# Splitting weight group 3 by transfers, clamp and sine at units 11 and 16, and a head shared by three engines

## The chip, the cores and the metric

The kernel runs on all 8 cores of one Trainium2 chip. Each core computes one eighth of the tokens (512 of 4096) with the full set of weights, and the cores do not exchange data. The metric is the device time in microseconds of the slowest core.

A core has five engines that run their own instruction streams in order and meet at semaphores: TensorE (PE in the profile, with PEld for weight loads), VectorE (DVE), ScalarE (ACT), GpSimd (POOL) and SyncE (SP). SP and GpSimd issue the transfers of this kernel: SP's go to the queue q1 (hardware_dynamic), GpSimd's all to the queue q0 (software_dynamic).

## The reference

A layer norm, and on its output a linear recurrent unit (a diagonal complex recurrence over time) and a mixture of experts with 64 small experts and a shared one; the three are added to the input.

```python
xn = _layernorm(x, axis=-1)                                   # (x - mean) / sqrt(var + eps)
x = x + _L0_attn_ref(xn, ...) + _L0_ffn_ref(xn, ...)

# recurrence: h_t = lambda * h_(t-1) + B x_t, out = real(C h) + x * D_skip
# experts:
rw = _route(x, gate_w, gate_bias)                             # top 8 of 64, in the best 4 of 8 groups
_mlp = lambda x, gw, uw, dw: jax.nn.silu(x @ gw.T) * (x @ uw.T) @ dw.T
expert_out = jax.vmap(lambda gw_, uw_, dw_: _mlp(x, gw_, uw_, dw_))(Wg, Wu, Wd)
routed = jnp.einsum('eth,te->th', expert_out, rw)
out = routed + _mlp(x, Sg, Su, Sd)
```

## The kernel before

**Units.** All experts are computed for all tokens. The hidden rows of the experts are packed 128 to a *unit*: units 0 and 1 belong to the shared expert, units 2 to 45 to the routed ones, in 11 groups of four (group i holds units 2+4i to 5+4i). A unit has a gate and an up product (weights x tokens, 128x512 each), then silu(gate) * up * routing weight on ScalarE and VectorE, then a down product that is summed in the bank p_y over all units. TensorE takes the units in order; a unit's down product trails its gate by 4 to 7 units (`DOWN_TRAIL`).

**Splitting.** Products are made in float32r in three passes: high part x high part, low x high, high x low (`three_passes`, L1009 to L1011). So each weight block (`group`, kind: gate, up, down; block number 3 x group + kind) and each unit's hidden values need a high part and a low part. For the units' hidden values ScalarE casts the high part (`hi`, L663) and GpSimd (or, for some units, VectorE) subtracts it from the value to get the low part (`lo`, L523). The down products of units 0 to 5 are not split (`full_down`, L1065).

**Two ways to split the weights.** Groups 0 to 3 come as raw float32 through SP; then ScalarE casts a block (`block_hi`, L621) and GpSimd subtracts (`block_lo`, L478). Block 0's low part is made by VectorE (L803). From group 4 on (`SUMMED_GROUPS`) no raw copy is kept: GpSimd issues a transfer that casts the group into w_hi (`high_part`, L485), ScalarE writes its negative into w_lo (`negate`, L639), and GpSimd issues a second transfer that adds the raw group to it (`low_part`, L490). The texts call these high(i) and low(i). The slots, that is the units in the engines' loops at which these steps stand, are the tables `SLOT_OF`, `HIGH_SLOT`, `NEGATE_SLOT` and `LOW_SLOT`.

**Order around the change.** GpSimd's stream begins with constants, the two rstd (L448, a power), shared_lo (L500, the low part of the shared expert's weights), then low parts of blocks, `rates` (four small instructions for the recurrence), the `pre_product` of units 0 to 4 (L507), `powers`, `lru_lo` (L494), and then its loop over units 5 to 44, in which per unit low_part, high_part, the unit's `lo`, a block's low part and a step of the recurrence (`between`) follow each other. ScalarE's loop runs over the units with silu (L651), hi of an earlier unit, a block's cast, negate, and a step of the recurrence (`recurrence`); VectorE's with up (L812), product (L827) and, for some units, the low part. VectorE's `turned`, GpSimd's `clamp` and ScalarE's `sine` and `cosine` make the tables of the recurrence.

**The head.** x is read token by token in four blocks of 128 tokens (two transfers of two blocks). VectorE takes mean and variance, GpSimd the power -1/2, VectorE normalises the four blocks (L791), TensorE turns each (L1001) into p_x, VectorE copies it to x_T (L796), ScalarE casts x_hi (L626) and shared_hi (L629), VectorE makes x_lo (L799). TensorE runs some matmuls on zeros (`warm`), then the routing logits from x_T (L1107), then unit 0 from x_hi and shared_hi (L1121), shared_lo (L1125) and x_lo (L1128), unit 1, and the first routed unit with blocks 0 and 1 (`first_routed`, L1047 and L1052).

Of the kernel before, what the change touches and what calls it, by code (L numbers as in the profile page):

```python
# [24 lines left out]
P = 128  # L25
# [30 lines left out]
def build(nc, x_tok, x_feat, small, shared_down, lru_mats, routed, out):  # L56
# [27 lines left out]
    SUMMED_GROUPS = range(4, GROUPS)  # L84
    W_RING = 5
    RAW_RING = 4
# [4 lines left out]
    with ctx:  # L91
# [11 lines left out]
        x_norm = sb("x_norm", [P, SUB, D])  # L103
        x_res = sb("x_res", [P, T])
# [22 lines left out]
        var_eps, rstd, minus_half = (sb(s, [P, SUB]) for s in ("var_eps", "rstd", "minus_half"))  # L127
# [34 lines left out]
        def part(k):  # L162
# [45 lines left out]
        stats_ready, mean_ready, var_eps_ready, rstd_ready, norm_ready = (  # L208
            sem(f"{s}_ready") for s in ("stats", "mean", "var_eps", "rstd", "norm"))
        x_turned, x_T_ready, x_hi_ready, x_lo_ready = (  # L210
            sem(s) for s in ("x_turned", "x_T_ready", "x_hi_ready", "x_lo_ready"))
# [76 lines left out]
        SLOT_OF = {9: 7, 10: 8, 5: 9, 8: 10, 11: 11}  # L288
        HIGH_SLOT = {5: 4, 9: 5} | {GU * i - 12: i for i in SUMMED_GROUPS[2:]}
        NEGATE_SLOT = {12: 4} | {GU * i - 6: i for i in SUMMED_GROUPS[1:]}  # L290
        LOW_SLOT = {10: 4} | {GU * i - 7: i for i in SUMMED_GROUPS[1:]}
# [139 lines left out]
        def _(pool):  # L431
# [43 lines left out]
            def block_lo(b):  # L475
                wait_block_hi(pool, b)
                wait_part_free(pool, b)
                pool.tensor_tensor(block_part(b, 1), raw_block(b), block_part(b, 0).bitcast(F32),  # L478
                                   ALU.subtract).then_inc(w_lo_ready, 1)
# [18 lines left out]
            pool.wait_ge(norm_ready, SUB)  # L498
# [19 lines left out]
            powers()  # L518
            lru_lo()
# [78 lines left out]
            between = {10: gamma, 15: clamp, 18: re_cos, 20: im_sin, 22: im_cos, 23: re_sin, 24: in_re, 26: in_im,  # L598
# [15 lines left out]
        def _(act):  # L614
# [112 lines left out]
            recurrence = {6: weight_out, 8: angle, 9: turns, 10: whole_turns, 23: decay_table, 18: sine, 19: cosine,  # L727
# [29 lines left out]
        def _(dve):  # L757
# [30 lines left out]
            for s in range(SUB):  # L788
                if s % (SUB // 2) == 0:
# [414 lines left out]
```

## Time and profile before

| | us |
|---|---|
| median of 3 runs (lowest, highest) | 114.67 (114.44 to 115.14) |
| the profiled execution's own time | 114.67 |
| its span, first to last instruction, slowest core (core 5) | 112.9 |
| spans of the 8 cores | 111.9 to 112.9 |

| engine | busy, us (share of the span) |
|---|---|
| TensorE, matmul | 107.9 (96%) |
| VectorE | 86.2 (76%) |
| GpSimd | 84.4 (75%) |
| ScalarE | 75.1 (67%) |

The rows further below are of core 5. Times count from the span's start. A row of the timeline gives start, duration, engine, line, operation, out<-in, shape and how many were merged (x4); in brackets stands how long the engine was idle before it and what ended that idle time. Instructions overlap a little with the next of the same engine, so the distance between two starts, not the duration, says how fast an engine goes through its stream.

### The profile page before, as it was taken

Reading aid. Unit: us, or ns where it says so; the run is one execution under the profiler, and the core shown is the slowest. Engines: PE = TensorE matmul, PEld = TensorE weight load, DVE = VectorE, ACT = ScalarE, POOL = GpSimd, SP = SyncE. Lnnn points to the kernel's source line nnn. Section 1 sums busy time; section 2 is a strip of 40 time slices with the busy share of each in tenths; the row PEclk is TensorE's granted clock in tenths of the full one; section 3 lists DMA queues with packets and bytes.
Section 4 is the critical chain, followed back from the end, with each engine's and each line's share of the span. In section 5 each row is a group of like instructions: output and inputs, shape, how many; then the busy total and the mean of one; then the engine's idle time right before and its main releaser. Section 6 shows DMA issues by size and latency. Waiting matters only on the chain.

```text
span 112.9 us, 1540 instructions; the slowest of 8 cores (111.9 to 112.9 us)
## 1 busy us (share of the span) xinstructions
PE 107.9 (96%) x461; PEld 82.1 (73%) x461; DVE 86.2 (76%) x179; ACT 75.1 (67%) x131; POOL 84.4 (75%) x90
## 2 busy tenths in 40 slices
PE   5899999999999999999899999999999999999990
PEld 2277788466688687788688888887788888888890
DVE  0689994999499747582896986999596796776991
ACT  4059999399588588559978694694684845563520
POOL 4437799999724999987699899879999977444400
PEclk9999999999999999999999999999999999999999
DMA  2999991000862680999997989778971930000002
GB/s 86 123 324 290 332 314 65 0 0 6 277 187 94 100 179 8 255 170 185 277 208 168 246 168 253 150 157 168 248 145 17 192 72 0 0 0 0 0 6 93
DMA packets 4040, 15.69 MB, mean 139 GB/s; under 512 B 448, under 2 KB 1216, under 8 KB 4032
## 3 DMA queue, kind: packets, MB, share of 16 engines
q0 software_dynamic: 2016, 11.01, 44.3%
q1 hardware_dynamic: 2016, 4.58, 14.1%
q8 instruction: 4, 0.07, 0.2%
q14 instruction: 4, 0.03, 0.1%
HBM read 15.33 MB, written 0.26 MB: 138 GB/s over the span
## 4 chain that ended last, share of the span: by engine, by line
PE 72%; DMA 8%; POOL 8%; ACT 6%; DVE 2%; issue 2%; ACTq 0%
PE p_u L1011 7%; PE p_u L1009 7%; PE p_u L1010 7%; PE p_g L1009 7%; PE p_g L1011 6%; PE p_g L1010 6%; DMA w_hi<-routed 6%; PE p_y L1010 6%; PE p_y L1009 6%; PE p_y L1011 5%; PE p_y L1065 5%; POOL hid_lo L523 3%; DMA x_in<-x_tok 2%; POOL w_lo L478 2%; PE p_s L1011 2%
## 5 line engine op out<-in xcount | busy, mean ns | idle before, releaser
L523 POOL TENSOR_TENSOR hid_lo<-hid,hid_hi 128x512 fp32r<-128x512 f32 x22 | 31.7, 1472 | 9.1 <-ACT hid_hi L663 9.0
L651 ACT ACTIVATE p_g<-p_g 128x512 f32<-128x512 f32 x34 | 19.9, 586 | 21.5 <-PE p_g L1011 21.4
L812 DVE TENSOR_TENSOR up_w<-p_u,weight_T 128x512 f32<-128x512 f32 x41 | 28.0, 683 | 6.9 <-PE p_u L1011 5.3
L1009 PE MATMUL p_u<-x_hi,w_hi 128*128 128x512 f32 x43 | 17.1, 398 | 0.0
L1011 PE MATMUL p_u<-x_lo,w_hi 128*128 128x512 f32 x43 | 17.1, 397 | 0.0
L1010 PE MATMUL p_u<-x_hi,w_lo 128*128 128x512 f32 x43 | 17.0, 395 | 0.0
L921 DVE TENSOR_TENSOR hid_lo<-p_g,hid_hi 128x512 fp32r<-128x512 f32 x13 | 9.0, 690 | 9.9 <-ACT hid_hi L663 9.9
L1009 PE MATMUL p_g<-x_hi,w_hi 128*128 128x512 f32 x36 | 15.7, 437 | 0.4 <-DVE hid_lo L921 0.4
L663 ACT CAST hid_hi<-hid 128x512 fp32r<-128x512 f32 x26 | 15.8, 612 | 0.0
L1009 PE MATMUL p_y<-hid_hi,w_hi 128*128 128x512 f32 x38 | 15.2, 399 | 0.0
L1010 PE MATMUL p_y<-hid_hi,w_lo 128*128 128x512 f32 x38 | 15.1, 396 | 0.0
L1011 PE MATMUL p_y<-hid_lo,w_hi 128*128 128x512 f32 x38 | 14.9, 392 | 0.0
L1011 PE MATMUL p_g<-x_lo,w_hi 128*128 128x512 f32 x36 | 14.3, 396 | 0.0
L1010 PE MATMUL p_g<-x_hi,w_lo 128*128 128x512 f32 x36 | 14.2, 396 | 0.0
L827 DVE TENSOR_TENSOR hid<-p_g,up_w 128x512 f32<-128x512 f32 x20 | 13.8, 688 | 0.6
L478 POOL TENSOR_TENSOR w_lo<-raw_w,w_hi 128x512 fp32r<-128x512 f32 x10 | 12.8, 1293 | 1.1 <-ACT w_hi L621 1.1
L639 ACT ACTIVATE w_lo<-w_hi 128x1536 fp32r<-128x1536 f32 x7 | 10.5, 1494 | 2.4 <-DMA w_hi<-routed 2.4
L490 POOL DMA_DIRECT2D w_lo<-routed x7 | 6.7, 951 | 4.4 <-ACT w_lo L639 4.4
L1009 PEld LDWEIGHTS p_g<-x_hi,w_hi 128*128 128x128 f32 x36 | 6.8, 188 | 3.9 <-issue 1.5
L1011 PEld LDWEIGHTS p_u<-x_lo,w_hi 128*128 128x128 f32 x43 | 8.1, 189 | 2.0
L1010 PEld LDWEIGHTS p_u<-x_hi,w_lo 128*128 128x128 f32 x43 | 8.1, 188 | 2.0
L1009 PEld LDWEIGHTS p_u<-x_hi,w_hi 128*128 128x128 f32 x43 | 8.1, 188 | 1.9
(186 smaller groups left out, 209.6 us busy)
## 6 DMA issues: line engine op xcount, KB each, us to landing
w_hi<-routed POOLq DMA_DIRECT2D x7, 768.0 KB, 6.7
w_lo<-routed POOLq DMA_DIRECT2D x7, 768.0 KB, 9.1
raw_w<-routed SPq DMA_DIRECT2D x3, 768.0 KB, 10.1
raw_w<-routed SPq DMA_DIRECT2D x3, 256.0 KB, 5.7
x_in<-x_tok SPq DMA_DIRECT2D x2, 128.0 KB, 2.7
raw_lru<-lru_mats SPq DMA_DIRECT2D x1, 256.0 KB, 8.0
x_res<-x_feat SPq DMA_DIRECT2D x1, 256.0 KB, 11.6
y_feat<-early_up SPq DMA_DIRECT2D x2, 128.0 KB, 1.7
```

The costliest lines, as they stand in the source:

```text
L478: pool.tensor_tensor(block_part(b, 1), raw_block(b), block_part(b, 0).bitcast(F32), ALU.subtract).then_inc(w_lo_ready, 1)
L490: pool.dma_start(group_parts(i, 1), group_source(i), accum_op=ALU.add).then_inc(low_summed[i], 16)
L523: pool.tensor_tensor(hid_parts[1][:, u % RING, :], hid[:, u % RING, :], hid_parts[0][:, u % RING, :].bitcast(F32), ALU.subtract).then_inc( ...
L639: act.activation(group_parts(i, 1), group_parts(i, 0).bitcast(F32), ACT.Copy, scale=-1.0).then_inc(negated, 1)
L651: act.activation(early_silus[u][0:rows(u), :] if u < EARLY else gate, gate, ACT.Silu).then_inc(silu_ready, 1)
L663: act.copy(hid_parts[0][:, u % RING, :], hid_place(u)).then_inc(hi_ready, 1)
L812: dve.tensor_tensor(up_w[:, u % UP_RING, :], banks[UP_BANK[u]][:, :], weight_T[:, :], ALU.mult).then_inc(up_ready, 1)
L827: dve.tensor_tensor(hid_place(u), banks[GATE_BANK[u]][:, :], up_w[:, u % UP_RING, :], ALU.mult).then_inc(hid_ready, 1)
L921: dve.tensor_tensor(hid_parts[1][:, u % RING, :], hid_place(u), hid_parts[0][:, u % RING, :].bitcast(F32), ALU.subtract).then_inc(lo_dve, 1)
L1009: pe.matmul(out_, w_hi, m_hi, start=start, stop=False)
L1010: pe.matmul(out_, w_lo, m_hi, start=False, stop=False)
L1011: return pe.matmul(out_, w_hi, m_lo, start=False, stop=stop)
```

## The change

Group 3 joins the groups that are split by transfers: its raw copy through SP, the three casts on ScalarE and the three subtractions on GpSimd go; a high part is issued from GpSimd ahead of the pre-products, a negation stands at unit 7 on ScalarE, a low part is issued from GpSimd behind `powers`. The ring of raw groups shrinks to 3, and blocks 5 and 8 take the slots 7 and 9. Clamp goes from slot 15 to 11, sine and cosine from 18 and 19 to 16 and 17. In the head ScalarE normalises the odd blocks (negative mean, centring, scaling, one instruction each) and copies the first half of x_T, VectorE does the even blocks and the second half; the first variance stands ahead of the second half's statistics; GpSimd makes block 0's low part, `rates` stands behind the low part of block 4, and one warm matmul is left of three behind the turns.

```diff
-    SUMMED_GROUPS = range(4, GROUPS)
+    SUMMED_GROUPS = range(3, GROUPS)
-    RAW_RING = 4
+    RAW_RING = 3
...
-        SLOT_OF = {9: 7, 10: 8, 5: 9, 8: 10, 11: 11}
-        HIGH_SLOT = {5: 4, 9: 5} | {GU * i - 12: i for i in SUMMED_GROUPS[2:]}
-        NEGATE_SLOT = {12: 4} | {GU * i - 6: i for i in SUMMED_GROUPS[1:]}
-        LOW_SLOT = {10: 4} | {GU * i - 7: i for i in SUMMED_GROUPS[1:]}
+        SLOT_OF = {5: 7, 8: 9}
+        HIGH_SLOT = {5: 4, 9: 5} | {GU * i - 12: i for i in SUMMED_GROUPS[3:]}
+        NEGATE_SLOT = {7: 3, 12: 4} | {GU * i - 6: i for i in SUMMED_GROUPS[2:]}
+        LOW_SLOT = {10: 4} | {GU * i - 7: i for i in SUMMED_GROUPS[2:]}
...
-            for b in HEAD_BLOCKS[1:4]:
+            for b in HEAD_BLOCKS[:4]:
                 block_lo(b)
-                if b == 1:
-                    rates()
+            rates()
+            high_part(3)
             for u in range(EARLY - 1):
                 pre_product(u)
...
             powers()
+            low_part(3)
             lru_lo()
...
-            between = {10: gamma, 15: clamp, 18: re_cos, 20: im_sin, 22: im_cos, 23: re_sin, 24: in_re, 26: in_im,
+            between = {10: gamma, 11: clamp, 18: re_cos, 20: im_sin, 22: im_cos, 23: re_sin, 24: in_re, 26: in_im,
...
             for h in range(2):
-
-                act.wait_ge(x_T_ready, h + 1)
+                act.wait_ge(mean_ready, h + 1)
+                act.activation(minus_mean[:, h:h + 1], mv[:, 2 * h + 1, 0:1], ACT.Copy, scale=-1.0).then_inc(
+                    minus_mean_ready, 1)
+                act.wait_ge(x_loaded[h], 16)
+                act.wait_ge(minus_mean_ready, h + 1)
+                act.activation(centred[:, h, :], x_in[:, 2 * h + 1, :], ACT.Identity,
+                               bias=minus_mean[:, h:h + 1]).then_inc(centred_ready, 1)
+                act.wait_ge(rstd_ready, h + 1)
+                act.wait_ge(centred_ready, h + 1)
+                act.activation(x_norm[:, 2 * h + 1, :], centred[:, h, :], ACT.Copy,
+                               scale=rstd[:, 2 * h + 1:2 * h + 2]).then_inc(odd_norm_ready, 1)
+            act.wait_ge(x_turned, 1)
+            act.copy(x_T[:, half(0)], p_x[0][:, 0:HALF_T]).then_inc(first_x_T_ready, 1)
+            for h in range(2):
+                if h == 1:
+                    act.wait_ge(second_x_T_ready, 1)
                 act.copy(x_hi[:, half(h)], p_x[h][:, 0:HALF_T]).then_inc(x_hi_ready, 1)
...
-            recurrence = {6: weight_out, 8: angle, 9: turns, 10: whole_turns, 23: decay_table, 18: sine, 19: cosine,
+            recurrence = {6: weight_out, 8: angle, 9: turns, 10: whole_turns, 23: decay_table, 16: sine, 17: cosine,
...
             means(0)
+            variances(0)
             dve.wait_ge(x_loaded[1], 16)
-            statistics(SUB // 2)
-            variances(0)
-            for s in range(SUB // 2 + 1, SUB):
+            for s in range(SUB // 2, SUB):
                 last = statistics(s)
             last.then_inc(stats_ready, 1)
             means(1)
             variances(1)
-            for s in range(SUB):
-                if s % (SUB // 2) == 0:
-                    dve.wait_ge(rstd_ready, s // (SUB // 2) + 1)
+            for h in range(2):
+                s = 2 * h
+                dve.wait_ge(rstd_ready, h + 1)
                 dve.tensor_scalar(x_norm[:, s, :], x_in[:, s, :], mv[:, s, 0:1], rstd[:, s:s + 1],
-                                  ALU.subtract, ALU.mult).then_inc(norm_ready, 1)
-            for h in range(2):
-
-                dve.wait_ge(x_turned, h + 1)
-                dve.tensor_copy(x_T[:, half(h)], p_x[h][:, 0:HALF_T]).then_inc(x_T_ready, 1)
+                                  ALU.subtract, ALU.mult).then_inc(even_norm_ready, 1)
+            dve.wait_ge(x_turned, 2)
+            dve.tensor_copy(x_T[:, half(1)], p_x[1][:, 0:HALF_T]).then_inc(second_x_T_ready, 1)
...
-            wait_block_hi(dve, 0)
-            dve.tensor_tensor(block_part(0, 1), raw_block(0), block_part(0, 0).bitcast(F32),
-                              ALU.subtract).then_inc(first_lo_ready, 1)
...
-            warm(3)
+            warm(1)
```

The order of the instructions on GpSimd, at two places. First the stream from shared_lo to the first pre-product (w_lo is a block's low part, cols the rates, hid<-hid,early_up a pre-product), of the kernel before:

```order
L500 TENSOR_TENSOR shared_lo<-small_in,shared_hi 128x368 [waits shared_hi_ready,norm_ready]
L478 TENSOR_TENSOR w_lo<-raw_w,w_hi 128x512 [waits w_hi_ready]
L455 TENSOR_TENSOR cols<-cols,small_in 128x2 [waits small_loaded]
L458 TENSOR_SCALAR cols<-cols 128x1 [waits rates_step]
L459 TENSOR_SCALAR cols<-cols 128x1
L460 TENSOR_SCALAR cols<-cols 128x1
L478 TENSOR_TENSOR w_lo<-raw_w,w_hi 128x512 [waits w_hi_ready] x2
L507 TENSOR_TENSOR hid<-hid,early_up 128x512 [waits early_ready,silu_ready]
```

The same place in the changed kernel:

```order
L504 TENSOR_TENSOR shared_lo<-small_in,shared_hi 128x368 [waits shared_hi_ready,even_norm_ready]
L482 TENSOR_TENSOR w_lo<-raw_w,w_hi 128x512 [waits w_hi_ready] x4
L459 TENSOR_TENSOR cols<-cols,small_in 128x2 [waits small_loaded]
L462 TENSOR_SCALAR cols<-cols 128x1 [waits rates_step]
L463 TENSOR_SCALAR cols<-cols 128x1
L464 TENSOR_SCALAR cols<-cols 128x1
L489 DMA w_hi<-routed 128x1536
L511 TENSOR_TENSOR hid<-hid,early_up 128x512 [waits early_ready,silu_ready]
```

Four blocks follow each other, the rates have moved behind them, and the issue of high(3) stands between them and the pre-products.

Then the stream from pre-product 4 to the low part of unit 10 (the first hid_lo), of the kernel before; the DMA rows for w_hi are high(4) and high(5), the one for w_lo is low(4):

```order
L507 TENSOR_TENSOR hid<-hid,early_up 128x512 [waits early_ready,silu_ready]
L464 TENSOR_TENSOR cols<-cols 128x2 [waits rates_step]
L494 TENSOR_TENSOR lru_w_lo<-raw_lru,lru_w_hi 128x512 [waits lru_hi_ready]
L485 DMA w_hi<-routed 128x1536
L478 TENSOR_TENSOR w_lo<-raw_w,w_hi 128x512 [waits w_hi_ready] x2
L485 DMA w_hi<-routed 128x1536 [waits y_done]
L478 TENSOR_TENSOR w_lo<-raw_w,w_hi 128x512 [waits w_hi_ready]
L490 DMA w_lo<-routed 128x1536 [waits negated]
L523 TENSOR_TENSOR hid_lo<-hid,hid_hi 128x512 [waits hi_ready]
L478 TENSOR_TENSOR w_lo<-raw_w,w_hi 128x512 [waits w_hi_ready]
```

The same place in the changed kernel; the first DMA row for w_lo is low(3), the second low(4):

```order
L511 TENSOR_TENSOR hid<-hid,early_up 128x512 [waits early_ready,silu_ready]
L468 TENSOR_TENSOR cols<-cols 128x2 [waits rates_step]
L494 DMA w_lo<-routed 128x1536 [waits negated]
L498 TENSOR_TENSOR lru_w_lo<-raw_lru,lru_w_hi 128x512 [waits lru_hi_ready]
L489 DMA w_hi<-routed 128x1536
L482 TENSOR_TENSOR w_lo<-raw_w,w_hi 128x512 [waits w_hi_ready]
L489 DMA w_hi<-routed 128x1536 [waits y_done]
L482 TENSOR_TENSOR w_lo<-raw_w,w_hi 128x512 [waits w_hi_ready]
L494 DMA w_lo<-routed 128x1536 [waits negated]
L528 TENSOR_TENSOR hid_lo<-hid,hid_hi 128x512 [waits hi_ready]
```

Low(3) now stands ahead of lru_lo and of high(4), two block low parts of group 3 are gone, and block 8's has moved ahead of low(4) and of unit 10's low part.

On ScalarE, from the copy of the first drive (unit 11) to the silu of unit 14, in the changed kernel (L658 is the negation of group 4, which stands at unit 12 as before):

```order
L664 COPY lru<-p_s 128x512 [waits drive_ready]
L670 ACTIVATE p_g<-p_g 128x512 [waits g_ready]
L682 CAST hid_hi<-hid 128x512 [waits hid_ready]
L658 ACTIVATE w_lo<-w_hi 128x1536 [waits high_loaded4]
L670 ACTIVATE p_g<-p_g 128x512 [waits g_ready]
L682 CAST hid_hi<-hid 128x512 [waits hid_ready]
L670 ACTIVATE p_g<-p_g 128x512 [waits g_ready]
```

In the kernel before, the same rows stand there with one more, the cast of block 11 behind the copy of the drive.

## Rows read from the trace of the kernel before

**Rows 1.** Page, head and part 1: busy us, share of the span, instructions.
```profile
span 112.9 us, 1540 instructions; the slowest of 8 cores (111.9 to 112.9 us)
...
PE 107.9 (96%) x461; PEld 82.1 (73%) x461; DVE 86.2 (76%) x179; ACT 75.1 (67%) x131; POOL 84.4 (75%) x90
```

**Rows 2.** Chain of waits in order of time: start us, us, what.
```profile
37.98 1.26 POOL w_lo L478
...
42.86 6.42 DMA w_hi<-routed
```

**Rows 3.** Timeline, TensorE: down passes of units 9 and 10, gate of unit 22.
```profile
38.88 0.39 PE L1011 MATMUL p_y<-hid_lo,w_hi 128*128 128x512 f32 x1
39.30 0.50 PE L1009 MATMUL p_y<-hid_hi,w_hi 128*128 128x512 f32 x1
...
54.70 0.47 PE L1009 MATMUL p_g<-x_hi,w_hi 128*128 128x512 f32 x1 [0.37 <-DVE hid_lo L921]
```

**Rows 4.** Timelines of ScalarE (first row) and GpSimd, 33 to 38 us.
```profile
33.64 1.49 ACT L639 ACTIVATE w_lo<-w_hi 128x1536 fp32r<-128x1536 f32 x1
...
35.44 0.92 POOL L490 DMA_DIRECT2D w_lo<-routed  x1 [3.74 <-ACT w_lo L639]
36.24 1.74 POOL L523 TENSOR_TENSOR hid_lo<-hid,hid_hi 128x512 fp32r<-128x512 f32 x1
```

**Rows 5.** Timeline of all engines, 5 to 9 us: the head.
```profile
5.27 1.27 DVE L791 TENSOR_SCALAR x_norm<-x_in,mv,rstd 128x128 f32<-128x128 f32 x4 [0.16 <-POOL rstd L448]
...
6.91 0.37 ACT L626 CAST x_hi<-p_g 128x256 fp32r<-128x256 f32 x1 [4.90 <-DVE x_T L796]
...
7.18 0.50 ACT L629 CAST shared_hi<-small_in 128x368 fp32r<-128x368 f32 x1
...
7.83 0.98 POOL L500 TENSOR_TENSOR shared_lo<-small_in,shared_hi 128x368 fp32r<-128x368 f32 x1 [1.92 <-ACT shared_hi L629]
...
8.86 0.50 PE L1125 MATMUL p_g<-x_hi,shared_lo 128*128 128x512 f32 x1
```

**Rows 6.** Timeline, GpSimd, 10 to 27 us: rates, block 4, pre-product 4, lru_lo, high(4).
```profile
10.67 0.69 POOL L455 TENSOR_TENSOR cols<-cols,small_in 128x2 f32<-128x2 f32 x1
...
11.94 0.21 POOL L460 TENSOR_SCALAR cols<-cols 128x1 f32<-128x1 f32 x1
...
13.93 1.30 POOL L478 TENSOR_TENSOR w_lo<-raw_w,w_hi 128x512 fp32r<-128x512 f32 x1 [0.31 <-ACT w_hi L621]
...
22.65 1.30 POOL L507 TENSOR_TENSOR hid<-hid,early_up 128x512 f32<-128x512 f32 x1
...
24.59 1.29 POOL L494 TENSOR_TENSOR lru_w_lo<-raw_lru,lru_w_hi 128x512 fp32r<-128x512 f32 x1
25.82 0.78 POOL L485 DMA_DIRECT2D w_hi<-routed  x1
```

**Rows 7.** By tile, landings: high(4), low(4), low(4) on core 3, low(5), high(7).
```profile
DMA to landing us min/median/max: 5.9/5.9/5.9
...
DMA to landing us min/median/max: 7.5/7.5/7.5
...
DMA to landing us min/median/max: 6.6/6.6/6.6
...
L490 POOL DMA_DIRECT2D w_lo<-routed x1: 939/939/939, 44.8 to 44.8; - x1
...
DMA to landing us min/median/max: 8.6/8.6/8.6
...
L485 POOL DMA_DIRECT2D w_hi<-routed x1: 904/904/904, 49.5 to 49.5; - x1
...
DMA to landing us min/median/max: 8.0/8.0/8.0
```

**Rows 8.** Timelines of ScalarE (silu of unit 11) and VectorE (up of unit 11).
```profile
30.21 0.58 ACT L651 ACTIVATE p_g<-p_g 128x512 f32<-128x512 f32 x1 [1.19 <-PE p_g L1011]
...
31.01 0.69 DVE L812 TENSOR_TENSOR up_w<-p_u,weight_T 128x512 f32<-128x512 f32 x1 [1.53 <-PE p_u L1011]
```

More of the change, by code:

```diff
@@ L103, in build @@
         x_norm = sb("x_norm", [P, SUB, D])
+        centred = sb("centred", [P, 2, D])
         x_res = sb("x_res", [P, T])
@@ L126, in build @@
         mv = sb("mv", [P, SUB, 2])
-        var_eps, rstd, minus_half = (sb(s, [P, SUB]) for s in ("var_eps", "rstd", "minus_half"))
+        var_eps, rstd, minus_half, minus_mean = (
+            sb(s, [P, SUB]) for s in ("var_eps", "rstd", "minus_half", "minus_mean"))
         sums = sb("sums", [P, SUB])
@@ L207, in build @@
             sem(s) for s in ("consts_ready", "ident_ready", "zeros_ready", "filled"))
[L208 to L211, printed above, removed]
+        stats_ready, mean_ready, var_eps_ready, minus_mean_ready, rstd_ready = (
+            sem(f"{s}_ready") for s in ("stats", "mean", "var_eps", "minus_mean", "rstd"))
+        centred_ready, even_norm_ready, odd_norm_ready = (
+            sem(f"{s}_ready") for s in ("centred", "even_norm", "odd_norm"))
+        x_turned, first_x_T_ready, second_x_T_ready, x_hi_ready, x_lo_ready = (
+            sem(s) for s in ("x_turned", "first_x_T_ready", "second_x_T_ready", "x_hi_ready", "x_lo_ready"))
         logits_ready, scores_ready, weight_turned, weight_T_ready = (
@@ L478, in block_lo @@
                 pool.tensor_tensor(block_part(b, 1), raw_block(b), block_part(b, 0).bitcast(F32),
[L479 removed]
+                                   ALU.subtract).then_inc(first_lo_ready if b == 0 else w_lo_ready, 1)
             def high_part(i):
@@ L495, in lru_lo @@
                                    ALU.subtract).then_inc(lru_lo_ready, 1)
-            pool.wait_ge(norm_ready, SUB)
+            pool.wait_ge(even_norm_ready, 2)
             pool.wait_ge(shared_hi_ready, 1)
@@ L946, in carry @@
             def carry():
+                dve.wait_ge(first_x_T_ready, 1)
                 dve.wait_ge(res_loaded, 16)
@@ L998, in _ @@
             for s in range(SUB):
-                pe.wait_ge(norm_ready, s + 1)
+                pe.wait_ge((even_norm_ready, odd_norm_ready)[s % 2], s // 2 + 1)
                 h, c = divmod(s, SUB // 2)
@@ L1104, in logits @@
             def logits(h):
-                pe.wait_ge(x_T_ready, h + 1)
+                pe.wait_ge((first_x_T_ready, second_x_T_ready)[h], 1)
                 for s in range(SUB)[subs(h)]:
```

## The prediction

> **What bounds the kernel now.** I read the page first, then the chain of waits, then the timelines engine by engine. The page's first lines [rows 1] give the span, 112.9 us, and TensorE busy for 107.9 us of it with 461 matmuls, 0.23 us each. So TensorE is the bound nearly everywhere. A change can win only before TensorE's stream starts, in the few places where the stream breaks, and behind its end; it loses where it breaks the stream anew. The profiled execution's own time is 114.67 us, the 112.9 us of the slowest core and 1.8 us around it, and it is the median of the three runs shown.
>
> In the chain of waits the reader is to look for pieces that are not TensorE [rows 2]: the low part of a weight block on GpSimd ending at 39.24, and the transfer w_hi of group 6 landing at 49.28. TensorE's timeline shows what they cost [rows 3]. The pass at 39.30 starts 0.42 us after the one before where 0.23 is usual, and lasts 0.50 where the usual is 0.40: 0.29 us lost. The pass at 54.70 has 0.37 us idle ahead and 0.07 too much in itself: 0.44 lost. The cause of the first is read on ScalarE and GpSimd [rows 4]: GpSimd stands 3.74 us for the negation of group 4 (33.64 to 35.13), issues the low part's transfer at 35.44, makes unit 10's low part (36.24 to 37.98), and only then the block that TensorE wants. Mark this pattern: unit 10's low part is done 2.85 us after the negation ends.
>
> At the start [rows 5] ScalarE has nothing to do for 4.90 us while VectorE normalises four blocks (5.27 to 6.54) and copies. Then come x_hi, shared_hi (7.18 to 7.68) and on GpSimd shared_lo (7.83 to 8.81), and TensorE's first pass that needs shared_lo starts at 8.86. Shared_lo is the join; from there the stream runs.
>
> **The change part by part.**
>
> Head. VectorE keeps two normalisations; ScalarE does the other two in three instructions each and then copies the first half of x_T ahead of x_hi. No row shows ScalarE on 128x128 or 128x1. Nearest are 128x256 at 0.37 and 128x368 at 0.50, following one another after 0.27 and 0.40 [rows 5]. I take 0.25 for the small ones and 0.4 for those with a scale or bias column. VectorE now computes the first variance ahead of the second half's statistics, so the second rstd comes about 0.15 later, near 6.05. ScalarE's last odd block then starts at 6.15, the x_T copy at 6.45, x_hi at 6.72, shared_hi at 6.98: shared_lo and the stream come 0.2 us sooner. Bounds: at 0.50 for each small instruction shared_hi comes 0.45 later, at 0.1 it comes 0.3 sooner. I take the gain of 0.2, since 128x128 holds half of the 0.37 row's elements. The two warm matmuls less are hidden, as shared_lo ends last.
>
> Block 0's low part moves from VectorE to GpSimd, at the 1.30 of its neighbours [rows 6]. Shared_lo, block 0 and block 1 together end 3.5 us after shared_lo starts (0.95, 1.25, 1.30). TensorE wants block 1 twelve passes behind its first shared_lo pass, 1.03 + 12 x 0.23 = 3.8. Hidden, with 0.3 to spare; what is late beyond that, TensorE loses one for one.
>
> Group 3. ScalarE loses three casts and GpSimd three low parts (1.3 each) in units 7 to 11. That removes what queued ahead of the block wanted at 39.30, so the 0.29 goes. What comes in stands earlier in GpSimd's queue. In before it runs without a pause from block 4's low part (13.93) to the issue of group 4's high part (25.82), 11.89 us [rows 6]. Block 4 starts at 13.7 now (its cast follows the head). Behind it are added: rates, formerly inside a pause (10.67 to 12.15, 1.48); the issue of group 3's high part (0.80, from 25.82 to the next instruction); and the issue of its low part (0.80, 35.44 to 36.24 in [rows 4]). So high(4) is issued at 13.7 + 11.9 + 3.1 = 28.65 instead of 25.82, and low(3), 0.80 + 1.23 ahead of it (lru_lo starts 1.23 before 25.82), at 26.6.
>
> High(3) leaves at 16.4 and lands near 22.3 (5.9 alone, [rows 7]); ScalarE waits for it at unit 7 and negates until 23.8, so unit 8's silu comes a good microsecond late. That is hidden: ScalarE is idle 1.19 before 30.21 [rows 8], and VectorE comes to that silu only behind pre-product 4's unit (26.0, below) and two further instructions of 0.7, after 27. Pre-product 4 moves from 22.65 to 24.7 and holds VectorE until 26.0; VectorE's 1.53 of idle time before 31.01 [rows 8] takes this up. Were it later by more than that, unit 11 and TensorE behind it would be late by the rest. Lru_lo ends at 28.65, ahead of the drive, which follows unit 11's up-projection (the one VectorE takes at 31.01). On SP's queue 768 KB go and x_res moves up; nobody waits for it before unit 44.
>
> What is not hidden is high(4). It is issued while low(3) is under way on GpSimd's one queue. Low(4), alone on it, took 7.5 us on this core and 6.6 on core 3. Low(5), issued at 44.8, landed 8.6 later at 53.4, and high(7), issued at 49.5 in its wake, landed 8.0 later at 57.5, 4.1 behind it [rows 7]; alone a high part took 5.9. So the queue works one transfer after the other. Low(3) lands at 26.6 + 7.5 = 34.1. For high(4) behind it I take 2.9: less than 4.1, as it has stood in the queue longer than high(7) did; ends 0 and 4.1. It lands at 37.0.
>
> ScalarE reaches this negation near 33.4 and now stands there for 3.6 us; queued behind are silu 13, hi 10 and all that follows, and GpSimd waits at low(4). Negation 1.52 and the 2.85 of [rows 4] put unit 10's low part at 37.0 + 4.37 = 41.4. TensorE would take that part where the block ended in before: a low part ready at 38.95 costs nothing (39.24 less 0.29), less the head's 0.2 is 38.75. Stall: landing - 34.4 = **2.6 us**.
>
> Clamp and sine earlier. The chain to 54.70 is high(6) landing at 49.28, its negation, sine and abs, and a cast. With sine and cosine at 16 and 17 the ScalarE part behind that negation is about a microsecond shorter, and high(6) is issued only about 1 us later while TensorE is 2 us later. The 0.44 goes. Bounds 0 to 0.44.
>
> Sum: 114.67 - 0.2 - 0.29 - 0.44 + 2.6 = **116.3 us**.
>
> A rule that would make it otherwise: the Trainium skill, "DMA: Bandwidth & Descriptors", section "Anatomy of one DMA — SWDGE (gpsimd) path", fits one such transfer as 2.0 us plus bytes over 436 GB/s; for 768 KB that is an estimate of 3.8 us. High(4) would land at 32.5, before ScalarE asks, the stall would be nil and the sum 113.7. The rows of this case, 5.9 alone and 8.0 behind another, are longer.
>
> **The rivals.**
> A, the forecast: in turn, with core 5's durations; 115.6 (landing 36.3) to 117.5 (38.2).
> B, in turn but quicker. Core 3's 6.6 and the same 2.9 put the landing at 36.1, the stall at 1.7, the time at 115.4; with 2.0 behind low(3), 114.5. For it: half the cores may be like core 3. Against: the slowest core counts.
> C, no stall, not slower than before: high(4) moves beside low(3) at its own 5.9 and lands at 34.55, or GpSimd's queue runs ahead of my count. It decides at a landing of 34.4. Time 113.7 to 113.9, to 113.3 with a better head. This is also the result of the page's fit. Against it stands high(7).
> D, ScalarE's small instructions cost 0.5 and the head loses 0.45 instead of gaining 0.2: 0.65 on top, 117.0 with A's stall.
> That the head change does nothing (ScalarE now being the late one) lies inside A's spread: 0.2.
>
> **How the numbers follow.** A 0.50, B 0.20, C 0.25, D 0.05. The time is A's. About 1% is what a measurement of this kernel can tell from no change: 113.5 and 115.8. Faster by over 1%: the lower third of C, 0.08. Slower: nine tenths of A and all of D, 0.50. Within 1%: 0.42. The range 113.7 to 117.5 leaves out C's lower part (0.1) and the top (0.05); A's own is 115.6 to 117.5.
>
> **What would show it.** Head: ScalarE's shared_hi starting near 7.0 against 7.18 (counted from x_in's landing), shared_lo still the join. Group 3: low(3) issued at 26.6, high(4) at 28.65 and landing about 3 us after low(3). Stall: ScalarE idle some 3.6 us before the negation at unit 12, waiting for w_hi<-routed; TensorE idle about 2.6 us between the down passes of units 9 and 10, released by GpSimd's hid_lo; none at 39.3 for w_lo and none before unit 22. If high(4) lands before 34.4 the forecast is wrong and C holds; if TensorE waits elsewhere, at the first blocks or at unit 8, a margin above was mis-sized.

## The result, and the profile after

The changed kernel is slower: a median of 118.53 us over six runs, beside 115.08 us for the kernel before on the same chip. The ratio is **1.030, with a 95% interval from 1.025 to 1.035**. The forecast was 116.3 us in a range of 113.7 to 117.5; the result lies above it. (The ratio rests on the two runs that count as fast, 117.92 and 119.14 us; three others, 117.62 to 119.21 us, count as slow because the fall of the clock described below struck more cores of one die than of the other, and one, 124.5 us, was disturbed besides.)

| | before | after |
|---|---|---|
| profiled execution, us | 114.67 | 117.62 |
| span of its slowest core, us | 112.9 (core 5) | 115.8 (core 4) |
| TensorE busy, us | 107.9 | 108.6 |

First the page after, which answers to [rows 1]; its third line here is the granted TensorE clock in 40 slices.

```profile
span 115.8 us, 1541 instructions; the slowest of 8 cores (112.9 to 115.8 us)
...
PE 108.6 (94%) x459; PEld 83.3 (72%) x459; DVE 87.3 (75%) x175; ACT 77.3 (67%) x136; POOL 82.9 (72%) x90
...
PEclk9999999999999985999999999999999999999999
```

Two slices stand out, the 8 and the 5 between 40 and 46 us; the same row of the page before is nines throughout. The view by core (span, mean granted clock) shows that not every core has them:

```profile
core 3: 115.5 us, clock 0.985
core 4: 115.8 us, clock 0.985
core 5: 112.9 us, clock 1.000
core 6: 113.1 us, clock 1.000
core 7: 113.8 us, clock 1.000
```

Cores 0 to 4 end at 115.5 to 115.8, cores 5 to 7 at 112.9 to 113.8. The timeline of TensorE on core 4 at the down passes of units 9 and 10, where [rows 3] had 0.29 us of loss (start, duration, then idle time and its releaser):

```profile
38.36 0.40 PE L1024 MATMUL p_y<-hid_lo,w_hi 128*128 128x512 f32 x1
41.73 0.47 PE L1022 MATMUL p_y<-hid_hi,w_hi 128*128 128x512 f32 x1 [2.97 <-POOL hid_lo L528]
...
42.53 0.63 PE L1022 MATMUL p_g<-x_hi,w_hi 128*128 128x512 f32 x1
42.95 0.63 PE L1023 MATMUL p_g<-x_hi,w_lo 128*128 128x512 f32 x1
...
45.51 0.56 PE L1023 MATMUL p_g<-x_hi,w_lo 128*128 128x512 f32 x1
45.91 0.40 PE L1024 MATMUL p_g<-x_lo,w_hi 128*128 128x512 f32 x1
```

There are two losses one behind the other. First the forecast wait: 2.97 us idle, 3.2 us from end to end less the usual 0.23. Then, from 42.53 to 45.51, eight passes start 0.43 us apart and not 0.23: the clock is at its lower level (1.2 in place of 2.4 GHz). Up to 45.91 that costs 1.6 us. The windows of the same core, whose column ahead of the DMA share is the granted clock, say the same:

```profile
36.00:38.50 2.50, 2.50 (x12) 1.90 (x11) 1.49 (x3) 0.92 (x1) 0.00 (x0) 1.00 0.59 206
38.50:42.00 3.50, 0.53 (x3) 0.30 (x2) 1.98 (x3) 3.50 (x7) 2.55 (x4) 1.00 0.01 4
42.00:46.00 4.00, 4.00 (x12) 3.13 (x11) 0.57 (x1) 2.08 (x3) 3.64 (x6) 0.57 0.93 177
```

TensorE stands (0.53 us busy of 3.5), and the clock falls to 0.57 in the stretch behind it. On core 5, where the wait is 1.53 us, the next passes keep their 0.23:

```profile
40.31 0.47 PE L1022 MATMUL p_y<-hid_hi,w_hi 128*128 128x512 f32 x1 [1.53 <-POOL hid_lo L528]
...
41.08 0.40 PE L1022 MATMUL p_g<-x_hi,w_hi 128*128 128x512 f32 x1
41.31 0.40 PE L1023 MATMUL p_g<-x_hi,w_lo 128*128 128x512 f32 x1
```

All eight cores, with the stall as the distance between the ends of the two down passes less 0.23:

| core | 0 | 1 | 2 | 3 | 4 | 5 | 6 | 7 |
|---|---|---|---|---|---|---|---|---|
| stall, us | 3.19 | 3.43 | 3.10 | 2.60 | 3.21 | 1.77 | 2.04 | 2.33 |
| clock fell | yes | yes | yes | yes | yes | no | no | no |

What came ahead of the wait, on ScalarE and GpSimd of core 4, answers to [rows 4]:

```profile
37.58 1.49 ACT L658 ACTIVATE w_lo<-w_hi 128x1536 fp32r<-128x1536 f32 x1 [4.59 <-DMA w_hi<-routed]
...
39.37 0.91 POOL L494 DMA_DIRECT2D w_lo<-routed  x1 [6.84 <-ACT w_lo L658]
40.18 1.40 POOL L528 TENSOR_TENSOR hid_lo<-hid,hid_hi 128x512 fp32r<-128x512 f32 x1
```

And GpSimd's issues with their landings, high(3), low(3) and high(4), which answer to [rows 6, 7]:

```profile
16.40 0.78 POOL L489 DMA_DIRECT2D w_hi<-routed  x1
...
DMA to landing us min/median/max: 5.2/5.2/5.2
...
26.60 0.93 POOL L494 DMA_DIRECT2D w_lo<-routed  x1
...
DMA to landing us min/median/max: 7.4/7.4/7.4
...
28.50 0.88 POOL L489 DMA_DIRECT2D w_hi<-routed  x1
...
DMA to landing us min/median/max: 9.1/9.1/9.1
```

High(4) lands at 28.5 + 9.1 = 37.6. ScalarE stands 4.59 us for it, GpSimd 6.84 us for ScalarE, TensorE 2.97 us for GpSimd. The head answers to [rows 5]:

```profile
6.97 0.51 ACT L648 CAST shared_hi<-small_in 128x368 fp32r<-128x368 f32 x1
...
7.63 0.98 POOL L504 TENSOR_TENSOR shared_lo<-small_in,shared_hi 128x368 fp32r<-128x368 f32 x1 [1.66 <-ACT shared_hi L648]
...
8.66 0.50 PE L1138 MATMUL p_g<-x_hi,shared_lo 128*128 128x512 f32 x1
```

### The profile page after: what moved, and what is told of

It reads as the page before. It is cut to its first block, busy times and chain, and to the rows that moved or that the text cites. A ratio compares the mean times of both kernels' runs of the same rounds, so it can differ in the third digit from the quotient of the medians.

```text
span 115.8 us, 1541 instructions; the slowest of 8 cores (112.9 to 115.8 us)
## 1 busy us (share of the span) xinstructions
PE 108.6 (94%) x459; PEld 83.3 (72%) x459; DVE 87.3 (75%) x175; ACT 77.3 (67%) x136; POOL 82.9 (72%) x90
## 4 chain that ended last, share of the span: by engine, by line
PE 62%; POOL 13%; ACT 10%; DMA 10%; issue 1%; DVE 1%; ACTq 0%; POOLq 0%
DMA w_hi<-routed 8%; PE p_y L1022 7%; PE p_y L1024 7%; PE p_y L1023 7%; PE p_u L1022 6%; PE p_u L1024 6%; PE p_u L1023 6%; PE p_g L1022 6%; PE p_g L1023 6%; PE p_g L1024 5%; POOL hid L511 5%; POOL w_lo L482 2%; DMA x_in<-x_tok 2%; ACT hid L670 2%; PE p_s L1022 2%; PE p_s L1023 2%
## 5 line engine op out<-in xcount | busy, mean ns | idle before, releaser
L528 POOL TENSOR_TENSOR hid_lo<-hid,hid_hi 128x512 fp32r<-128x512 f32 x22 | 29.8, 1359 | 8.6 <-ACT hid_hi L682 8.5
L658 ACT ACTIVATE w_lo<-w_hi 128x1536 fp32r<-128x1536 f32 x8 | 11.9, 1492 | 5.9 <-DMA w_hi<-routed 5.9
L494 POOL DMA_DIRECT2D w_lo<-routed x8 | 7.3, 908 | 7.4 <-ACT w_lo L658 7.3
L482 POOL TENSOR_TENSOR w_lo<-raw_w,w_hi 128x512 fp32r<-128x512 f32 x8 | 10.8, 1363 | 1.3 <-ACT w_hi L626 1.3
L1022 PEld LDWEIGHTS p_y<-hid_hi,w_hi 128*128 128x128 f32 x38 | 7.2, 188 | 4.8 <-issue 3.4
```

What stands on the lines that cost most here:

```text
L494: pool.dma_start(group_parts(i, 1), group_source(i), accum_op=ALU.add).then_inc(low_summed[i], 16)
L528: pool.tensor_tensor(hid_parts[1][:, u % RING, :], hid[:, u % RING, :], hid_parts[0][:, u % RING, :].bitcast(F32), ALU.subtract).then_inc( ...
L658: act.activation(group_parts(i, 1), group_parts(i, 0).bitcast(F32), ACT.Copy, scale=-1.0).then_inc(negated, 1)
L1022: pe.matmul(out_, w_hi, m_hi, start=start, stop=False)
```

## The experiments

Theory after the result: high(4), behind low(3) in GpSimd's queue, makes TensorE wait, and the wait brings the clock down, a second loss. Rivals: the time is lost elsewhere (head, ScalarE's small instructions, more traffic), or the clock is only a sign. The names e1, e2, ... are the kernels' labels. Chips differ: on that of e5, e8, e9_high4_next and e10 the kernel before took 117.14 us and the mean granted clock lay near 0.975 (0.96 to 0.99) on nearly all cores of every kernel; so ratios to the kernel before are compared.

**High(4) issued ahead of low(3): e1_high4_first.**

```diff
-        HIGH_SLOT = {5: 4, 9: 5} | ...
+        HIGH_SLOT = {9: 5} | ...
+            high_part(4)
             for b in HEAD_BLOCKS[4:]:
                 block_lo(b)
```

> The changed kernel with one move: GpSimd issues high(4) after pre-product 4's predecessors, ahead of the low parts of blocks 6 and 7, pre-product 4 and low(3), and no longer from slot 4. Theory (queue plus clock): high(4) is issued near 22 us and lands near 28, with nothing ahead of it in the queue; low(3) then comes behind it and lands near 34 to 35, which group 3 has to spare (its unit 8 is ready for it later than that or waits under 1 us). Group 4's hid_lo is there before unit 10's down pass wants it, no stall of 1.8 to 3.4 us, the granted clock stays 1.0 on all cores: 113.5 to 115, so 3 to 4.5 us below the changed kernel. Rival 1 (high(4)'s lateness is not what costs: the time is lost in the head or late): stays within 1 us of the changed kernel, 117 to 119. Rival 2 (the queue only swaps victims): low(3) is late for unit 8 by as much, a stall of 2 to 3 us moves there, 116 to 118.

Measured: 113.91 us, ratio **0.990 (0.987 to 0.992)**. TensorE's timeline on core 4, down passes of units 9 and 10:

```profile
38.88 0.40 PE L1025 MATMUL p_y<-hid_lo,w_hi 128*128 128x512 f32 x1
39.12 0.40 PE L1023 MATMUL p_y<-hid_hi,w_hi 128*128 128x512 f32 x1
```

They follow one another after 0.24 us, and no core shows a lower clock there. This one move takes back the whole loss and 1% more. The issue placed ahead of pre-product 4 costs 0.3 us at 28 us on every core: from the start of the last pass ahead of the four down passes there to the start of the third gate pass behind them it is 2.69 to 2.73 us, where the kernel before and the changed kernel take 2.42. (The expectation of e9_high4_next puts this at 0.50, which is too much.)

**The wait filled with passes on zeros: e2_zero_passes and e12_six_passes.**

```diff
+                if u == 10:
+                    for _ in range(12):   # 6 in e12_six_passes
+                        pe.matmul(p_y[:, :], zeros[:, 0:P], zeros[:, :], start=False, stop=False)
                 wait_lo(pe, u)
```

> The changed kernel with 12 more TensorE passes on zeros (about 0.21 us each, 2.5 us together), which add nothing to the sum, between unit 9's down pass and the wait for unit 10's low half. high(4) stays as late as in the changed kernel (lands 36 to 37.6), so the wait stays; TensorE only works through it. Theory (the granted clock at 0.5 for 3.4 us after the idle wait is a cost of its own, 1.6 to 1.9 us on five of eight cores): clock stays 1.0, unit 10's passes take 0.23 us each and not 0.43, time 115.3 to 116.8, some 1.5 to 2.5 us below the changed kernel. Rival (the clock record is only a sign, and the time is all in the wait): 117.3 to 119, within 1 us of the changed kernel or a little above it.

> The changed kernel with 6 passes on zeros (1.3 us; they add nothing to the sum) ahead of the wait for unit 10's low half, in place of the 12 of e2_zero_passes. high(4) is as late as in the changed kernel, so TensorE's next useful pass starts no sooner; it idles 1.3 to 2.1 us of the 2.6 to 3.4. Theory (idling of 2 us or less leaves the clock alone, as on cores 5 and 6 of the changed kernel, 1.77 and 2.04): no fall of the granted clock, the same time as with 12 passes: 1.010 to 1.017 of before. Rival (any wait there brings the clock down on the cores on which it fell in the changed kernel): 1.025 to 1.035.

Measured: e2 116.59 us, ratio 1.013 (1.010 to 1.016); e12 116.85 us, 1.015 (1.011 to 1.019); the changed kernel 1.030. TensorE on core 1 of e2:

```profile
38.56 2.76 PE L1084 MATMUL p_y<-zeros 128*128 128x512 bf16 x12
40.98 0.58 PE L1022 MATMUL p_y<-hid_hi,w_hi 128*128 128x512 f32 x1
...
41.85 0.40 PE L1022 MATMUL p_g<-x_hi,w_hi 128*128 128x512 f32 x1
42.08 0.40 PE L1023 MATMUL p_g<-x_hi,w_lo 128*128 128x512 f32 x1
```

On this core high(4) is about as late as in the changed kernel (28.4 to 36.7), unit 10's down pass starts at 40.98, and the passes behind it keep 0.23. Measured as in the table above, the stalls of e2 are 2.60 us on six cores, where the zeros themselves outlast the wait, and 3.51 and 3.95 on the other two: in the mean no shorter than in the changed kernel. No core lost its clock there. The longest of them is on core 4:

```profile
38.53 2.76 PE L1084 MATMUL p_y<-zeros 128*128 128x512 bf16 x12
42.37 0.50 PE L1022 MATMUL p_y<-hid_hi,w_hi 128*128 128x512 f32 x1 [1.08 <-POOL hid_lo L528]
...
43.17 0.40 PE L1022 MATMUL p_g<-x_hi,w_hi 128*128 128x512 f32 x1
43.40 0.40 PE L1023 MATMUL p_g<-x_hi,w_lo 128*128 128x512 f32 x1
```

It goes on 3.95 us late, 0.74 more than core 4 of the changed kernel, and yet its span is 115.0 us, 0.8 less (the kernel before took 115.20 us on the one chip, 115.08 on the other); the ratio is 1.013 in place of 1.030. So the clock is a loss of its own, and filling the wait with passes that add nothing to the sum prevents it; the 1.08 us that this core still stood idle did not bring the clock down.

E12 says less. In its profiled execution no core lost its clock there either, but its stalls, 1.3 to 2.5 us, are shorter than most in the table. And in another of its four runs, 118.09 us, core 4 shows a mean clock of 0.985 and the longest span. Whether it fell behind this wait is open: no trace of that run was kept, and in one of 23 runs of the kernel before on another chip a core shows 0.985 too.

**Group 3 alone, and the rates put back: e3_group3_alone, e7_rates_in_pause.** Both issue low(3) and high(4) some 1.3 us earlier. E3 is the kernel before with SUMMED_GROUPS, RAW_RING, the slot tables and the calls of high_part(3) and low_part(3) of the change; e7 is the changed kernel with

```diff
             for b in HEAD_BLOCKS[:4]:
                 block_lo(b)
-            rates()
+                if b == 1:
+                    rates()
```

> The kernel before with group 3's split by transfers alone: no change to the head, clamp and sine at 15 and 18, and the rates stay in GpSimd's pause. high(4) goes out 1 to 1.5 us earlier than in the changed kernel, still behind low(3) in the queue; it lands 35 to 36. Theory (queue plus clock): stall of 0.8 to 2 us at unit 10's down pass, below the 2.6 us from which every core of the changed kernel lost its clock, so most cores keep 1.0: 115 to 116.5, that is 0.5 to 1.5 above before and 1.5 to 3 below the changed kernel. If the clock falls on it too: 117 to 118. Rival (the head is what made the changed kernel slow): within 0.5 of before, 114.3 to 115.2.

> The changed kernel with the rates back behind block 1's low part in GpSimd's pause; low(3) and high(4) then go out 1.0 to 1.4 us earlier. Theory (the stall at unit 10's down pass follows high(4)'s landing one for one, and the clock falls only behind the longest stalls): high(4) lands near 35 to 36.5, stall 0.7 to 2.0 us, the granted clock stays at its level on most cores: 1.005 to 1.018 of the kernel before, 1.2 to 2.8 us below the changed kernel. Rival (low(3) and high(4) take their turn at a time that the queue sets, not GpSimd): stall and clock as in the changed kernel, 1.025 to 1.035.

Measured: e3 1.017 (1.010 to 1.023), e7 1.005 (1.001 to 1.009). In e3 the stalls are 0 to 2.30 us, and only core 1, with 2.30, lost its clock; it is the slowest, 115.7 us beside 111.6 to 114.0. In e7 they are 0.12 to 2.15 us, and only core 7, with 2.15, lost it: 114.7 beside 110.8 to 112.8. So group 3's transfers alone carry the loss, and the head's move of the rates adds to it by a later issue. Over the profiled executions of these two and of the changed kernel, each stall of 2.60 us or more came with a fall, none of 2.04 or less did, and of 2.15, 2.30 and 2.33 two did.

**The changed kernel without group 3: e4_raw_group3, and with the rates back too: e10_raw_rates_in_pause.** In e4 SUMMED_GROUPS, RAW_RING, the slot tables and the calls for group 3 are those of before; e10 adds the edit of e7.

> The changed kernel without its group 3 part: head as changed, clamp and sine at units 11 and 16, group 3 again split by ScalarE and GpSimd from raw weights, and high(4) in its place of before, so issued near 26 with an empty queue. Theory: no stall at unit 10, no clock drop, the head worth 0.05, the wait at 54.7 gone (0.3 to 0.4): 113.8 to 114.8, at or 0.2 to 0.5 below before. Rival (head or small ScalarE instructions cost time): 115.3 to 117, slower than before.

> The changed kernel without its group 3 part (group 3 split from raw weights, as in e4_raw_group3), and with the rates back behind block 1's low part in GpSimd's pause. e4_raw_group3 lost 1.3 us at 39.6 us on every core where the kernel before loses 0.3: VectorE's hid_lo began 0.16 us after GpSimd's hid_lo and took 3.07 us in place of 0.68, until GpSimd's second 128x512 subtraction had ended. Theory (the two engines stand in each other's way, and who begins first decides; moved rates make GpSimd 0.3 to 1.5 us later, so it began when VectorE's turn came): with the rates in the pause, GpSimd's and VectorE's order there is that of before, the 1.3 falls to 0.3 or 0: 113.6 to 114.3. Rival (the order at 36 us does not hang on the rates, as the negation that GpSimd waits for sets it): 1.3 us stay lost, 114.4 to 115.

Measured: e4 0.996 (0.994 to 0.998), e10 0.996 (0.993 to 0.998). The wait for high(4) and the fall of the clock are gone, so the head and the sine do not make the kernel slow. But e4 loses 1.3 us at 39 on every core, where before loses 0.3. The timeline of VectorE (first row) and GpSimd on core 2 of e4:

```profile
36.13 3.07 DVE L937 TENSOR_TENSOR hid_lo<-hid,hid_hi 128x512 fp32r<-128x512 f32 x1
...
35.97 1.44 POOL L526 TENSOR_TENSOR hid_lo<-hid,hid_hi 128x512 fp32r<-128x512 f32 x1
37.22 1.42 POOL L482 TENSOR_TENSOR w_lo<-raw_w,w_hi 128x512 fp32r<-128x512 f32 x1
```

The same on core 1 of e10:

```profile
36.70 0.68 DVE L938 TENSOR_TENSOR hid_lo<-hid,hid_hi 128x512 fp32r<-128x512 f32 x1
...
36.78 1.74 POOL L527 TENSOR_TENSOR hid_lo<-hid,hid_hi 128x512 fp32r<-128x512 f32 x1
```

Where VectorE begins 0.08 us ahead of GpSimd, its subtraction takes 0.68 us and GpSimd's the longer 1.74. Where it begins 0.16 us behind, it takes 3.07 and ends at 39.20, 0.56 behind the end of GpSimd's second subtraction (38.64). The Trainium skill, "SBUF — State Buffer", section "SBUF: two separate sides", tells of a port pair that the two engines share: who begins first has it, the other stands. The trace agrees, and here VectorE stood through two of GpSimd's instructions in a row. In e10 that loss falls to 0.4 at most, but on cores 4 to 7 another 0.4 appears near 48 us, and the time misses the gain of 0.4 us and more over e4 that was expected. E4 and e10 ran on different chips, and on core 1 of e10 TensorE's passes follow one another after 0.26 us there and not 0.23; so that the moved rates set the order of the two engines is not shown. Why e10 gains nothing over e4 was not followed further.

**Clamp and sine alone: e5_clamp_sine_alone.** The table entries 11: clamp, 16: sine and 17: cosine in the kernel before.

> The kernel before with clamp at unit 11 and sine and cosine at 16 and 17, nothing else. The kernel before loses 0.4 to 0.6 us near 55 us on some cores (core 5 in its profiled run, which is then its slowest core at 112.9 us where the others take 111.9 to 112.5). Theory: this wait goes on every core, the slowest core is one of the others: 114.5 to 115.0, 0.2 to 0.6 below before. Rival (the wait at 55 comes from elsewhere, or goes to another place): 115.0 to 115.6, no difference.

Measured: 0.999 (0.997 to 1.001), no difference: the rival. TensorE on core 7 near 47 us, a gate or up pass and the down pass behind it:

```profile
47.17 0.39 PE L1011 MATMUL p_u<-x_lo,w_hi 128*128 128x512 f32 x1
47.69 0.50 PE L1009 MATMUL p_y<-hid_hi,w_hi 128*128 128x512 f32 x1
```

The wait near 55 us, which the kernel before had on core 5 alone, is gone, and one of 0.40 stands at 46 to 48 us, on every core, where the kernel before had 0.1 at most.

**Other places for high(4): e8_group3_high4_first, e9_high4_next.** E8 is e3 with e1's edit. E9 is the changed kernel with

```diff
             pre_product(EARLY - 1)
+            high_part(4)
             powers()
             low_part(3)
```

and slot 5 free of it as in e1.

> The kernel before with group 3's split by transfers alone (as e3_group3_alone) and high(4) issued ahead of the low parts of blocks 6 and 7. Theory (what slowed the changed kernel is the place of high(4) in the queue and nothing else of the group 3 part): no stall near 40, clock 1.0 on all cores, the 0.3 at 39.3 of before gone; pre-product 4 is later by one issue (0.6 us), but GpSimd is 1 to 1.5 us ahead of the changed kernel here, so 0 to 0.3 are lost near 28: 114.3 to 115.0. Rival (splitting group 3 by transfers costs in itself, through more traffic of the queue or ScalarE's negation): 115.3 to 116.5.

> The changed kernel with high(4) issued right behind pre-product 4, still ahead of the powers and of low(3), and no longer from slot 4. In the first run that issued it earlier yet (e1_high4_first, ahead of the low parts of blocks 6 and 7), TensorE lost 0.50 us at 28.1 us on every core, because pre-product 4 came 0.6 us later (25.3 to 26.6) and VectorE waited for it. Theory (that 0.50 is the price of the 0.60 us issue ahead of pre-product 4): high(4) goes out near 24.8 and lands near 30 to 31, the wait at 28.1 is gone, low(3) goes out near 27.2 as there and lands near 34 to 35, nothing stalls between 36 and 48: 113.2 to 113.7, 0.2 to 0.6 below e1_high4_first. Rival 1 (the wait at 28.1 has another cause): 113.8 to 114.2. Rival 2 (high(4) is again late): a stall of 1 us or more at 40, 114.5 to 117.

> The kernel of e9_high4_next once more (high(4) issued right behind pre-product 4), beside the next one on one chip. Expected again 0.983 to 0.990 of the kernel before, and no stall between 36 and 48 us.

Measured: e8 0.993 (0.991 to 0.995); e9 0.987 (0.985 to 0.990), and again 0.990 (0.986 to 0.994). E8 takes group 3's transfers into the kernel before without the late high(4), and that is quicker than before. In e9_again the loss at 28 us is gone; three cores lose 0.13 to 0.40 at 37 instead, and e1 and e9 cannot be told apart by time.

**The head alone: e11_old_head.** E9 with the head, block 0 and the rates of the kernel before.

> The kernel of e9_high4_next with the head of the kernel before: group 3 by transfers, high(4) right behind pre-product 4, clamp and sine at 11 and 16, but VectorE normalises all four blocks, makes block 0's low part, and the rates stay in GpSimd's pause. What stands between the two is the head alone. Theory 1 (the head is worth about 0.05 us, as the traces of the changed kernel's fast cores show: shared_hi's first pass 3.74 us behind x_in's landing in place of 3.79): within 0.3 us of e9_again. Theory 2 (it is worth the 0.2 us that was forecast, or more): 0.3 to 0.7 above e9_again.

Measured: 0.993 (0.991 to 0.995), 0.37 us above e9_again, though the two intervals overlap. That is the second theory's number; but the traces do not put it in the head. One stretch of 160 passes near the end of the stream (its first and last rows stand in the next experiment), counted between ends, takes 36.22 to 36.24 us on every core of every kernel so far with the new head, and 36.40 with the old, those of e11 among them.

**Where the tiles lie: e13 to e16.** The change's new tile minus_mean, 16 bytes a partition, pushes all tiles behind it.

```diff
+        spare = sb("spare", [P, SUB])      # e13_spare_16 (kernel before), e16_spare_more (e9)
         sums = sb("sums", [P, SUB])
+        spare = sb("spare", [P, 2, D])     # e14_spare_1024 (kernel before)
         x_res = sb("x_res", [P, T])
         state_parts = ...
+        minus_mean = sb("minus_mean", [P, SUB])   # e15_mean_last (e9), not behind minus_half
```

> The kernel before with one tile more, of 16 bytes a partition and never used, declared where the changed kernel declares minus_mean, so that the tiles behind it (shared, raw_w, w_hi, w_lo, hid and the rest) lie elsewhere in SBUF. No instruction is added. Theory 1 (a pass takes 226.4 ns or 227.5 ns by where its operands lie): the last 160 passes take 36.22 us in place of 36.40, the kernel is 0.3 to 0.5 us quicker: 0.995 to 0.998 of before. Theory 2 (the head's instructions, or the order that they bring, make the passes quicker): 36.40 as before, 0.998 to 1.002.

> The kernel before with one tile more, of 1024 bytes a partition and never used, declared where the changed kernel declares centred, ahead of x_res, x_T, x_hi and all that follows. Theory 1a (a push by 1024 bytes is what matters): the last 160 passes take 36.22 us, 0.995 to 0.998 of before. Theory 1b (only the small push of 16 bytes matters, as RAW_RING 3 in place of 4 pushes by thousands of bytes and left 36.40 as it was): 36.40, 0.998 to 1.002. Theory 2 (not the place of the tiles): 36.40 too, told from 1b by e13_spare_16.

> The kernel of e9_high4_next with minus_mean declared behind all other tiles, so that it pushes none; the same instructions. Theory 1b: the last 160 passes take 36.40 us in place of 36.22, the kernel loses 0.3 to 0.5 us: 0.992 to 0.995 of before. Theory 1a and theory 2: 36.22 and 0.986 to 0.991, as e9_again.

> The kernel of e9_high4_next with a further tile of 16 bytes a partition, unused, behind minus_mean: all that lies behind is pushed once more. Theory 1b: the passes change once more, to 36.40 us or to a third value between 36.0 and 36.6, and the time with them: 0.985 to 0.995 of before. Theory 2: 36.22 and 0.986 to 0.991, as e9_again.

Measured: e13 0.997 (0.994 to 0.999), e14 1.000 (0.998 to 1.003), e15 0.989 (0.986 to 0.992), e16 0.988 (0.985 to 0.991). From TensorE's timeline on core 3, the starts of the same two passes, 160 apart, first of the kernel before, then of e13:

```profile
69.84 0.40 PE L1009 MATMUL p_y<-hid_hi,w_hi 128*128 128x512 f32 x1
...
106.35 0.28 PE L1010 MATMUL p_s<-state_hi,lru_w_lo 128*128 128x256 f32 x1
```

```profile
69.91 0.40 PE L1010 MATMUL p_y<-hid_hi,w_hi 128*128 128x512 f32 x1
...
106.25 0.28 PE L1011 MATMUL p_s<-state_hi,lru_w_lo 128*128 128x256 f32 x1
```

36.51 us and 36.34: an unused tile of 16 bytes makes a pass 1.1 ns shorter in the mean, which would be 0.46 us over the kernel's 435 fp32r passes if all gained as much. The tile of 1024 bytes changes nothing. E15, with minus_mean out of the way, goes the other way:

```profile
69.72 0.39 PE L1023 MATMUL p_y<-hid_hi,w_hi 128*128 128x512 f32 x1
...
106.22 0.28 PE L1024 MATMUL p_s<-state_hi,lru_w_lo 128*128 128x256 f32 x1
```

36.50, with the same instructions as e9. So the place of the tiles sets the pass time, and not the head's instructions. E16, which pushes all by 16 bytes once more, keeps the short passes (36.21 to 36.22 between ends), where theory 1b expected another change; which places make passes short stays open. In time e13 gains 0.35%; of the 0.3 to 0.5 us that e15 was expected to lose nothing shows, as its interval overlaps those of e16 and e9_again.

## Why the prediction was wrong, step by step

**The queue: right.** On core 4 high(3) left at 16.40 (16.4 forecast) and landed at 21.6 (22.3); low(3) left at 26.60 (26.6) and landed at 34.0 (34.1); high(4) left at 28.50 (28.65) and landed 3.6 behind low(3) (2.9; over the cores 2.3 to 4.2), at 37.6 (37.0). Rival C falls with it, and so does the fit of the Trainium skill, "DMA: Bandwidth & Descriptors", section "Anatomy of one DMA — SWDGE (gpsimd) path": by it an estimate of 3.8 us, where 5.2 alone and 9.1 behind low(3) were measured.

**The stall: right in place and cause, a little small.** Forecast 2.6, measured 3.2 on core 4 and 1.8 to 3.4 over the cores. The difference is that of high(4)'s landing, 37.6 in place of 37.0. That it comes out so exactly is luck: unit 10's low part was done 4.0 us after the landing and not 4.37, and TensorE was ready for it some 0.4 us sooner than was counted (its pass ahead starts at 38.36), and the two cancel.

**The sum: here it failed.** "Stall: landing - 34.4 = 2.6 us" was taken as the whole price of the wait, as if the passes behind it ran on at 0.23. On five cores they did not: on core 4 the passes behind it took 1.6 us more at the lower clock. The kernel before gave no such row, since TensorE never lost over 0.6 us at one place in it; that the price behind a long wait was unknown belonged in the range, and was not there. The Trainium skill, "TensorE: Matmul & The Clock Gate", section "HAM oscillation — how this bites in real kernels", tells of a kernel that pays for each wait for a transfer a second time, in cold passes behind it. The trace agrees: 0.57 of the clock behind 2.97 us of idling, and e2 shows it as a cost.

**The two waits of [rows 3].** The 0.29 at 39.30 went with group 3's casts: e1 and e9_again lose nothing there. The other was read too small. The row ahead of the pass at 54.70 is

```profile
53.94 0.40 PE L1011 MATMUL p_y<-hid_lo,w_hi 128*128 128x512 f32 x1
```

so the two start 0.76 us apart where 0.23 is usual, and with the 0.07 in the pass itself 0.60 was lost, not 0.44: passes overlap, and the 0.37 of idle time leaves that out. This wait stood on core 5 alone and made it the slowest. In the changed kernel no core loses more than 0.2 there, but clamp and sine alone only move the wait to 46 to 48 us (e5). What takes it away from there was not shown. That GpSimd has less to do without group 3 would be a reason, but e4, where GpSimd keeps that work, has no such wait either, behind the 1.3 us that it loses at 39.

**The head: right in size, with one part unforeseen.** On the profiled cores, where x_in's second half lands at 3.95 and 3.97, the first pass with shared_lo starts at 8.66 in place of 8.86: the 0.2 that was forecast. Over all cores of the kernels run with a full clock it is 0.13 (end of the second pass of x_lo with shared_hi at 9.98 before, 9.85 after, in the mean). ScalarE's small instructions took 0.18 (128x1) and 0.40 (128x128, with a column), where 0.25 and 0.4 were assumed. Not foreseen was the gain, about 0.5 us by e13's passes, that the new tile's place gives.

With the measured terms: 114.67 - 0.2 - 0.29 - 0.60 + 3.2 + 1.6 - 0.5 = 117.9, against 117.62. The 0.3 between them is not accounted for. This is the profiled execution, the quickest of the six. In those of 119.14 and 119.21 us the slowest core shows a mean clock of 0.971, so it lost twice as much of it as core 4 here (0.985); no trace of them was kept, and why the clock cost more there is open.

What was to be hidden was hidden: block 0's low part, ScalarE's wait for high(3) (1.32 us), the later pre-product 4 (24.68, forecast 24.7).

## What to carry to other kernels

A wait of the bounding engine is not priced by its length alone: look how long that engine has ever stood in the trace at hand, and beyond that length add a bound for slower passes behind the wait. When a transfer is taken into a queue that serves in turn, the one with the near deadline has to be issued first: here that one move turned 3% slower into 1% faster. And when a change adds a tile, compare the same run of passes before and after, since in e13 the place of the tiles alone moved the kernel before by 0.35%.

## What the chip did that was not expected

- In the profiled executions the granted clock fell to its lower level behind every stall of 2.60 us and more without zeros in it and behind two of the three of 2.15 to 2.33, stayed there for some 3 us and cost 1.6 us on core 4; with 12 passes on zeros in the wait no core of four runs shows a fall.
- An unused tile of 16 bytes a partition took 1.1 ns (0.5%) off an fp32r pass, in the mean over 160; one of 1024 bytes did nothing.
- A subtraction on VectorE took 3.07 us in place of 0.68, where GpSimd had begun one 0.16 us earlier and followed it with another.
